# One stage for norm, unit length, split and turn in the third layer; a turn inside the choice stage; a new order for the first chunk of the scan

### What does this kernel compute?

```python
def selective_scan(u, delta, A, Bs, Cs, Dskip, delta_bias):        # layer 0
    delta = softplus(delta + delta_bias)
    dbu = delta * u
    h = exp(delta * A) * h + dbu * B                               # along 3136 tokens, 4 directions
    y = sum_n(h * C)
...
t = _to_tokens(x)                                                  # layer 2
t = t + attn(_ln_t(t)); t = t + ffn(_ln_t(t))
def attn(x):
    xn = x / maximum(norm(x, axis=-1), 1e-12)
    sim = softmax(xn @ xn.T / 0.5)                                 # rows, then columns
    ...
def ffn(x):
    probs = softmax(x @ gate_w.T + gate_b, axis=1)                 # over tokens
    vals, idx = top_k(probs.T, 8)                                  # each of 64 experts takes 8 tokens
    ...
```

### Which lines change?

`unit_norm_stage` does the work of `lna`, `unit`, `sl` and `tx` as one pipeline over the 7 slices. It takes one variance and makes two square roots of it: with the epsilon for the norm, and without it, times 128, for the length. So it has two diagonals on GpSimd and two products on TensorE that spread them, and two multiplications on VectorE. `choice_stage` gains the transposes of `tg` and their copies by ScalarE, four of them ahead of its exponential and three behind it. In the scan, the first chunk's rows go through a bank of `slot`, and not `prep`; its raw step size is computed before the bf16 parts of its rows; the copies of the parts stand between ScalarE's softplus functions; and the two final additions of its softplus go from TensorE to VectorE.

```diff
+        def rows_bank(q):
+            return prep if q else slot[:, 1, :]
...
                 project(0)
+                raw_delta(0)                 # waits for xs_ready, no longer for stk_ready
                 less(0, 0, hi_ready, less_hi)
                 less(1, 0, mid_ready, less_mid)
-                raw_delta(0)
-                softplus_part(0, 0)
-                softplus_part(0, 1)
                 spread(0)
...
                 copy_projection(0)
+                softplus_exp(0)
                 copy_mid(0)
+                softplus_log(0)
                 copy_low(0)
-                softplus_exp(0)
-                softplus_log(0)
                 one_more(0)
                 keep_delta(0)
...
                 softplus_total(0)
+                for n, (part, ready) in enumerate(((decay, total_ready), (one, less_ready))):
+                    dve.wait_ge(ready, 1)
+                    m = dve.tensor_tensor(prep[:, 0:CH], prep[:, 0:CH], part[:, :], ALU.add)
+                    m.then_inc(first_sum, 1)
+                    dve.wait_ge(first_sum, n + 1)
                 weigh_input(0)
...
+def unit_norm_stage(nc, src, xl, xn, parts, turned, w):
+    MEANS, ROWS = 2, 3
+    TO_SUMS, TO_INVERSE, TO_SPREAD, TO_SCALE = 2, 3, 4, 5
...
+                def turn(k):                                                    # PE
+                    pe.wait_ge(normed, k + 1)
+                    wait(pe, kept, k - 1)
+                    for t in range(PER):
+                        m = pe.transpose(ps_turn[0:BT, k % 2, t * P:(t + 1) * P], xl[:, (k * PER + t) * BT:(k * PER + t + 1) * BT],
+                                         w["ident"][:, :])
+                    m.then_inc(flipped, 1)
+                for i in range(NSUB + TO_SCALE + 1):
+                    if i < NSUB:
+                        wait(pe, centred, i - MEANS + 1)
+                        pe.matmul(ps_mean[:, i % MEANS, 0:SUB], w["mean128"][:, :], src[:, cut(i)], ...)
+                    k = i - TO_SUMS
+                    if 0 <= k < NSUB:
+                        pe.wait_ge(squared, k + 1)
+                        wait(pe, std_ready, 2 * k)
+                        for t in range(PER):
+                            m = pe.matmul(ps_var[0:BT, t:t + 1], square[:, k % 3, t * BT:(t + 1) * BT], w["mean128"][:, 0:1], ...)
+                    k = i - TO_SPREAD
+                    if 0 <= k < NSUB:
+                        for v in range(2):
+                            n = 2 * k + v
+                            pe.wait_ge(diag_ready, n + 1)
+                            if n >= ROWS:
+                                m = n - ROWS
+                                pe.wait_ge((normed, united)[m % 2], m // 2 + 1)
+                            pe.matmul(ps_row[:, n % ROWS, 0:SUB], w["ones"][0:BT, :], diag[:, k % 2, v, :, :]..., ...)
+                    k = i - TO_SCALE - 1
+                    if 0 <= k < NSUB:
+                        turn(k)
...
+                for i in range(NSUB + TO_SCALE + 1):                            # DVE
+                    if i < NSUB:
+                        dve.tensor_tensor(xl[:, cut(i)], src[:, cut(i)], ps_mean[:, i % MEANS, 0:SUB], ALU.subtract)
+                    k = i - TO_INVERSE
+                    if 0 <= k < NSUB:
+                        dve.reciprocal(rstd[:, k, 0, :], std[:, k, :])
+                        dve.tensor_tensor(length[:, k, :], length[:, k, :], rstd[:, k, 0, :], ALU.mult)
+                        dve.tensor_scalar(length[:, k, :], length[:, k, :], 1e-12, None, ALU.max)
+                        dve.reciprocal(rstd[:, k, 1, :], length[:, k, :])
+                    k = i - TO_SCALE
+                    if 0 <= k < NSUB:
+                        dve.tensor_tensor(xl[:, cut(k)], xl[:, cut(k)], ps_row[:, 2 * k % ROWS, 0:SUB], ALU.mult)
+                        dve.tensor_tensor(xn[:, cut(k)], xl[:, cut(k)], ps_row[:, (2 * k + 1) % ROWS, 0:SUB], ALU.mult)
+                    k = i - TO_SCALE - 1
+                    if 0 <= k < NSUB:
+                        dve.tensor_tensor(parts[:, 1, cut(k)], xn[:, cut(k)], parts[:, 0, cut(k)], ALU.subtract)
...
 def choice_stage(nc, xg, wm, turned, w):
+                for g in range(NSUB):                                           # PE, behind the seven scores
+                    wait(pe, copied, g - 3)
+                    for k in range(PER):
+                        t = g * PER + k
+                        m = pe.transpose(turns[0:BT, g % 4, k * P:(k + 1) * P], xg[:, t * BT:(t + 1) * BT], w["ident"][:, :])
+                    m.then_inc(flipped, 1)
...
+                for g in range(4):                                              # ACT
+                    keep(g)
                 act.wait_ge(step, 2)
                 act.activation(wm[:, :], logit[:, :], ACT.Exp, bias=low[:, 0:1], accum_out=total[:, 0:1]).then_inc(grown, 1)
+                for g in range(4, NSUB):
+                    keep(g)
...
-                column_norm_stage(nc, "lna", t, xl, 1, w, mean=w["mean128"][:, :], eps=w["eps"][:, 0:1])
-                    column_norm_stage(nc, "unit", xl, xn, 1, w, floor=1e-12)
-                    split_stage(nc, xn[:, 0, :], xp)
-                    turn_stage(nc, "tx", xl[:, 0, :], P, xt, w)
+                    unit_norm_stage(nc, t[:, 0, :], xl[:, 0, :], xn[:, 0, :], xp, xt, w)
-                    choice_stage(nc, xl[:, 0, :], wm, w)
-                    turn_stage(nc, "tg", xl[:, 0, :], P, xt, w)
+                    choice_stage(nc, xl[:, 0, :], wm, xt, w)
```

More of the change, by code:

```diff
@@ L518, in scan_stage @@
         ones_set, stored, z_loaded = sem("ones_set"), sem("stored"), sem("z_loaded")
+        first_sum = sem("first_sum")
         c_loaded = [sem(f"c_loaded{n}") for n in range(NST)]
@@ L575, in project @@
                     wait(pe, delta_ready, 2 * q)
+                    bank = rows_bank(q)
                     for j in range(2):
@@ L578, in project @@
                             v = chunk_view(u, half, k, c)[:, 7 * j:7 * j + 7, :]
-                            m = pe.matmul(prep[0:40, j * WIDE:j * WIDE + HCH], w["xproj"][:, half, k, :], v,
+                            m = pe.matmul(bank[0:40, j * WIDE:j * WIDE + HCH], w["xproj"][:, half, k, :], v,
                                           start=(half == 0), stop=False, skip_group_check=True)
@@ L586, in less @@
                     for j in range(2):
-                        m = pe.matmul(prep[0:32, j * WIDE:j * WIDE + HCH], w["negident"][rows, :],
+                        m = pe.matmul(rows_bank(q)[0:32, j * WIDE:j * WIDE + HCH], w["negident"][rows, :],
                                       stk[rows, q % 2, j * HCH:(j + 1) * HCH], start=False, stop=(part == 1), skip_group_check=True)
@@ L592, in raw_delta @@
                     q, half = divmod(t, 2)
-                    pe.wait_ge(stk_ready, q + 1)
+                    if t:
+                        pe.wait_ge(stk_ready, q + 1)
+                    else:
+                        pe.wait_ge(xs_ready, 1)
                     wait(pe, delta_ready, t)
@@ L661, in copy_projection @@
                     wait(act, stored, 16 * q)
-                    act.copy(split(xs[0:40, :]), pair(prep[0:40, :])).then_inc(xs_ready, 1)
+                    act.copy(split(xs[0:40, :]), pair(rows_bank(q)[0:40, :])).then_inc(xs_ready, 1)
                     if q >= 2:
                         act.wait_ge(b_ready, dve_items(2 * NST * (q - 1)))
-                    act.copy(split(stk[0:32, q % 2, :]), pair(prep[0:32, :])).then_inc(hi_ready, 1)
+                    act.copy(split(stk[0:32, q % 2, :]), pair(rows_bank(q)[0:32, :])).then_inc(hi_ready, 1)
                 def copy_mid(q):
                     act.wait_ge(less_hi, q + 1)
-                    act.copy(split(stk[32:64, q % 2, :]), pair(prep[0:32, :])).then_inc(mid_ready, 1)
+                    act.copy(split(stk[32:64, q % 2, :]), pair(rows_bank(q)[0:32, :])).then_inc(mid_ready, 1)
                 def copy_low(q):
                     act.wait_ge(less_mid, q + 1)
-                    act.copy(split(stk[64:96, q % 2, :]), pair(prep[0:32, :])).then_inc(stk_ready, 1)
+                    act.copy(split(stk[64:96, q % 2, :]), pair(rows_bank(q)[0:32, :])).then_inc(stk_ready, 1)
                 def softplus_exp(t):
                     act.wait_ge(raw_ready, t + 1)
-                    wait(act, sum_ready, t)
+                    wait(act, sum_ready, t - 1)
+                    wait(act, first_sum, 2 if t else 0)
                     act.activation(decay[:, :], prep[:, 0:CH], ACT.Abs).then_inc(abs_ready, 1)
@@ L756, in weigh_input @@
                     q, half = divmod(t, 2)
-                    dve.wait_ge(sum_ready, t + 1)
+                    wait(dve, sum_ready, t)
                     wait(dve, pool_dbu_ready, pool_items(NST * (t - 1)) if t >= 2 else 0)
@@ L909, in turn_stage, with cut, _ @@
         sem.clear()
-def split_stage(nc, src, parts):
+def unit_norm_stage(nc, src, xl, xn, parts, turned, w):
+    MEANS, ROWS = 2, 3
```

(106 more changed lines are left out.)

### Where does the old version spend its time?

How to read it: one execution, slowest core, us unless ns; L and a number is a source line. 1 busy time by engine, 2 the same in 40 slices (tenths; PEclk the granted TensorE clock), 3 DMA queues, 4 the chain that set the end, 5 groups by cost and what they waited for, 6 DMA issues and landing times. The chain is left out here.

```text
span 11075.8 us, 118046 instructions
## 1 busy us (share of the span) xinstructions
PE 9067.8 (82%) x33048; PEld 5137.7 (46%) x33048; DVE 8100.4 (73%) x8629; ACT 5106.5 (46%) x9595; POOL 6161.1 (56%) x3720
## 2 busy tenths in 40 slices
PE   7888878888878888788888799898989896777787
PEld 3333333333333333333333799755554643444444
DVE  7999979999879999799998211153626272877968
ACT  4556535555445555355554010164645451344344
POOL 5999949999859999499998000101010100633623
PEclk9999989999989999899999899898989897577677
DMA  3333323333233333233332000273736454000000
GB/s 110 117 102 108 118 86 102 112 123 104 85 111 116 102 106 120 85 102 113 122 103 85 38 0 0 73 226 101 214 112 187 139 161 146 0 15 15 0 15 6
DMA packets 315744, 1046.49 MB, mean 94 GB/s; under 512 B 36709, under 2 KB 52397, under 8 KB 309942
## 3 DMA queue, kind: packets, MB, share of 16 engines
q1 hardware_dynamic: 315290, 1041.42, 30.1%
HBM read 835.63 MB, written 205.65 MB: 94 GB/s over the span
## 5 line engine op out<-in xcount | busy, mean ns | idle before, releaser
L835 POOL TENSOR_TENSOR sc_g<-sc_h,sc_cs 128x784 f32<-128x784 f32 x2048 | 3776.8, 1866 | 183.1 <-DVE sc_h L796 171.1
L624 PE MATMUL sc_ps_y<-sc_g,ident 128*128 128x392 f32 x8192 | 3226.2, 534 | 107.6 <-DVE y L769 96.5
L796 DVE TENSOR_TENSOR_SCAN sc_h<-sc_a,sc_state,sc_slot 128x784 f32<-128x784 f32 x1216 | 2245.8, 1847 | 52.0 <-ACT sc_a L700 8.8
L624 PEld LDWEIGHTS sc_ps_y<-sc_g,ident 128*128 128x128 f32 x8192 | 1592.3, 205 | 1313.6 <-issue 399.7
L828 POOL TENSOR_TENSOR sc_dbu<-sc_du,sc_bs 128x784 f32<-128x784 f32 x832 | 1544.3, 1856 | 101.7 <-DVE sc_du L759 101.7
L796 DVE TENSOR_TENSOR_SCAN sc_h<-sc_slot,sc_state,sc_dbu 128x784 f32<-128x784 f32 x832 | 1524.3, 1832 | 20.7 <-POOL sc_dbu L828 19.6
L700 ACT ACTIVATE sc_slot<-sc_delta,w_A 128x784 f32<-128x784 f32 x832 | 763.2, 917 | 1205.8 <-DVE sc_h L796 1204.3
L777 DVE TENSOR_TENSOR sc_slot<-sc_du,sc_slot 128x784 f32<-128x784 f32 x1216 | 1167.0, 960 | 152.9 <-PE sc_slot L615 152.7
L615 PE MATMUL sc_slot<-sc_stk,w_sel 96*128 96x512 bf16 (+1 forms) x2432 | 624.5, 339 | 742.8 <-DVE sc_h L796 737.0
L700 ACT ACTIVATE sc_a<-sc_delta,w_A 128x784 f32<-128x784 f32 x1216 | 1133.4, 937 | 14.4 <-DVE sc_h L796 12.0
L615 PEld LDWEIGHTS sc_slot<-sc_stk,w_sel 96*128 96x128 bf16 x2432 | 171.6, 98 | 1416.5 <-DVE sc_h L796 1241.5
(11 more groups left out here) (305 smaller groups left out, 13269.3 us busy)
## 6 DMA issues: line engine op xcount, KB each, us to landing
sc_cs<-scan_rows SPq DMA_DIRECT2D x1024, 392.0 KB, 3.9
sc_bs<-scan_rows SPq DMA_DIRECT2D x448, 392.0 KB, 4.8
similarities<-ra_grown SPq DMA_DIRECT2D x112, 784.0 KB, 4.6
rb_prob<-similarities SPq DMA_DIRECT2D x112, 784.0 KB, 5.4
similarities<-ra_grown SPq DMA_DIRECT2D x112, 588.0 KB, 5.0
rb_prob<-similarities SPq DMA_DIRECT2D x112, 588.0 KB, 5.0
ex_up<-in_w SPq DMA_DIRECT2D x16, 1024.0 KB, 9.3
ex_down<-in_w SPq DMA_DIRECT2D x16, 1024.0 KB, 7.1
```

Of the source, the lines that this page charges most:

```text
L624: m = pe.matmul(ps_y[:, j, 0:HCH], w["ident"][:, :], g[:, i % GR, j * HCH:(j + 1) * HCH], start=(n == 0), stop=(n == NST - 1))
L796: dve.tensor_tensor_scan(h[:, i % HR, order], decays[:, order], inputs[:, order], state[:, k, s:s + 1], ALU.mult, ALU.add).then_inc(h_read ...
L835: pool.tensor_tensor(g[:, i % GR, :], h[:, i % HR, :], cs[:, n, :], ALU.mult).then_inc(g_ready, 1)
```

### How long did it take before?

| | before |
|---|---|
| time, median of 3 runs | 11081.77 us (11073.29 to 11087.2) |
| profiled execution | 11077.45 us, span 11075.8 us |
| busy TensorE / VectorE / ScalarE / GpSimd | 82% / 73% / 46% / 56% |
| GpSimd's longest group, `sc_g` in the scan | 3776.8 us, 2048 instructions |
| VectorE's longest group, `sc_h` in the scan | 2245.8 us, 1216 instructions |

### What did the forecast say?

The prediction took all three places to stand alone on the path, so that savings come off the end: 84 (merged stage) + 31 (turn) + 18 (scan) = 133 us, so about 10950 us, range 10910 to 11000.

### Faster or slower?

The kernel now needs 0.91% less time.

The changed kernel took 10980.5 us, the median of five runs (10970.91 to 11024.6), against 11081.77 before (five runs too, 11067.21 to 11087.2). The ratio is 0.9909, with a 95% interval of 0.9891 to 0.9926: faster by 101 us, between 82 and 121. The profiled execution took 10980.5 us with a span of 10978.6, which is 97.2 less than the span of before.

The account below looks back on a forecast made before the run.

Parts of the forecast that it names:

- What acts stands alone on the path, so what shortens there comes off the end: All three changed places: stages of layer 2 end before the next begins, so savings come off the end, four times.
- The merged stage takes 36 us: Norm, unit length, split and turn of layer 2, 56.8 us a batch before: 36 us merged, 21 saved.
- called it 28 us: TensorE in the merged stage, at the old turn's pace: about 4 us a slice, 28 us for seven.
- The forecast had 84: Merged stage of layer 2: 21 us saved a batch, 84 in all.
- a fill of 7: Merged stage: the fill is about 7 us.
- Slower at the pace of the old unit stage, 60 us: Merged stage at 1.84 us per spreading product, 60 us or more; scan 2% slower: about 11150 us; slower 0.02.
- VectorE has 3.4 us a slice: Merged stage: VectorE has some 3.4 us of work a slice.
- The turn saves 8 us a batch, 31 in all: Separate turn before pooling, about 8 us a batch: its transposes lie under VectorE's passes in the choice, 31 us saved.
- The scan's start saves 18 us: Scan start, first rows to weighing: 17.6 us should become about 13, 18 us in all.

### Why the forecast came true in its direction, and was a third too large

The kernel became faster by 101 us (ratio 0.9909); 133 us were forecast, a time of 10950, and 10980.5 was measured, inside the stated 10910 to 11000. The main cause is that four stages of layer 2 which each paid their own fill and drain became one pipeline, with one variance in place of two: that stretch went from 228.8 to 162.6 us over four batches, 66 of the 97 us that the profiled span lost. The scan's start gave about 21 us in this profile and the turn inside the choice about 23, net of what TensorE's lower clock costs right behind it; the rest of layer 2 ran 16 us longer. What the forecast had wrong is the clock at which TensorE would run: the merged stage stood at half clock for a third to a half of its time.

- *What acts stands alone on the path, so what shortens there comes off the end.* Right for the scan: with its new start alone the kernel took a ratio of 0.9975. Only partly right in layer 2: with the merged stage alone the stretch lost 65.9 us and the whole only 40 (23 to 51). The stages behind, their code unchanged, ran longer. In the fully changed kernel the similarity sums give back 4.6 us and the two norms behind them 8.5. In the sums it can be seen where: in the first batch they took 3.0 us more, half of it at their start, at a granted clock of 0.76 where it was 1.00, and half in their last seven products, which took 7.65 us at 0.78 and not 6.18 at 1.00. The norms go with the clock as well: in all eight kernels the first of them takes 24 to 26 us at a granted clock of 0.84 to 0.96, 30 to 32 at 0.69 and 0.68, and 37 at 0.52, and most of the 8.5 us is one batch at 0.68. The kernel with only the scan changed, its layer 2 that of before, has such batches too and took 27 us longer in layer 2. So the return goes with TensorE's clock; whether the change makes such batches more frequent, one profile of each kernel does not settle.
- *The merged stage takes 36 us.* This is the term that was mis-sized: it took 38.9 to 42.4, which is 18 of the 32 us that were missing. The forecast priced TensorE's work by the old turn, 0.22 us per 128 columns and so 0.77 per 448, and called it 28 us. But the old turn ran at about half clock; these lines are the turn before, and the same 28 transposes inside the choice after (the third number from the end is the granted clock):

```profile
7146.65:7152.77 6.12, 6.12 (x28) 5.76 (x28) 0.00 (x0) 3.52 (x6) 0.00 (x0) 0.52 0.00 0
```

```profile
7554.36:7557.63 3.27, 3.27 (x29) 3.02 (x28) 3.16 (x3) 2.57 (x5) 0.00 (x0) 1.00 0.00 0
```

A transpose is one instruction and a product of 448 columns is two, and such products come every 0.75 us at 1.00 and every 1.50 at 0.50. So the price of 0.77 fits a product at full clock, by two slips that cancel: that is luck. TensorE was busy for 26.5 us in a batch where the clock was 1.00 throughout, and for 35.9 us in the first batch of the changed kernel, where it was 0.50 for 20 us in all. With products that nobody reads laid under the load ahead of the stage and into its fill, the clock was 1.00 throughout in two batches and for all but 7 us in the other two, and the stage took 35.6 to 36.7 us, 84.3 us less than before over four batches. The forecast had 84. So the clock is what it had left out; that the total then agrees so closely is in part luck too, as its parts do not: the first normalized slice came 13 us in, where a fill of 7 had been put, and the slices behind it came after 4.4, three times 3.1 and twice 1.8 us, and not every 4. The old four stages had a lower clock still, 0.70 on average, so the clock is no loss against them, and no run shows what they would have taken at 1.00. The Trainium skill, in "TensorE: Matmul & The Clock Gate", section "What's actually happening", says that the slow state is the default and that activity releases it; the trace agrees on the two levels, 0.50 and 1.00, and shows besides that the stage stayed at 0.50 for 14 us in which TensorE is shown busy for 13.9.
- *Slower at the pace of the old unit stage, 60 us.* This was the stated way to a slower kernel. It was the right mechanism, and part of it came: half clock, but for 20 us of 42 in the first and third batch and for 13 of 39 in the others.
- *VectorE has 3.4 us a slice.* Measured 24.8 us for the seven, some 3.5 a slice, but with something in it that was not foreseen: a floor of four elements that took 0.81 us and not 0.17, since GpSimd's diagonal had started just ahead of it. With that diagonal held back until the floor was done VectorE was busy for 22.0 us, and three slices a batch came after 2.87 us and not 3.12, about 1 us a batch less. The Trainium skill, in "SBUF — State Buffer", section "Who interferes with whom", says that GpSimd shares a pair of ports with VectorE, that whichever starts first holds it for the whole instruction, and that `tensor_scalar` is among the operations with a mode that takes both ports; this case's trace agrees, the floor ending within 0.03 us of the diagonal.
- *The turn saves 8 us a batch, 31 in all.* The choice and the turn together saved 27.1 us over four batches. What was missed lies behind them: with the turn right ahead of it, the turn of the weights had run at a granted clock of 1.00; now it runs at 0.50, behind 12.57 us in which TensorE was idle. That stage took 17.2 us over four batches where it had taken 12.7. With products laid under VectorE's passes it took 12.8, so these 4.5 us are shown to be the clock. The pooling is 2.7 us longer as well, but that came also in the kernels in which the choice is that of before, so it is not the turn's. This part was not run alone.
- *The scan's start saves 18 us.* Right in kind, and too small: 21 in the profile of the changed kernel, 28 (8 to 49) by itself. Five other profiles with the new start reach the next layer 28 to 35 us sooner than the two with the old one. The weighing came 6.0 us sooner in the first batch and not 4.6: the raw step size, now started right behind the projection, took 1.58 us where it had taken 2.98, at a granted clock of 1.00 and not 0.50, which was not in the forecast.

### What carries over to other kernels?

Short stages that each leave every engine half idle are worth merging, even where little work goes away: here four stages over seven slices, 57 us together, became one of 39 to 42, with only the second variance gone and VectorE busy for longer. Count the merged stage's TensorE work at the clock that its fill will be granted, not at that of a dense stretch, look up the clock of the row that a price is taken from, and look at what a removed stage did for the clock of the one behind it. Where VectorE and GpSimd hand small tensors back and forth, put VectorE's small SBUF operations ahead of the instruction that releases GpSimd.

### What did the runs show of the hardware that was not expected?

- A VectorE operation on 112 x 4 elements took 0.81 us beside a GpSimd multiplication and 0.17 us ahead of it, in 28 cases of 28 each.
- The same merged stage, unchanged, took 36.3 us in one batch and 41.9 to 42.6 in the three others of one execution: in the short one the granted clock was 1.00 from 7 us on, in the others it was back at 0.50 for 12 us or more. Work added to TensorE ahead of the stage and where it waited made the stage shorter: 144.5 us over four batches, against 162.6.
- The experts and the fourth layer, their code the same in all eight kernels, took 1859 to 1869 us in six of them and 1891 and 1892 in the two that add products to the loads of layer 2; no run shows why.
- A norm whose code is the same in all eight kernels took 24.0 us at a granted clock of 0.96, 31.8 at 0.68 and 37.0 at 0.52.
